# A stack of four graph layers on one core: another order of the steady loop, with fill and drain written out

**Profile.** The page is one execution under the profiler, slowest core; times in us unless marked ns, Lnnn a source line. Parts: engine busy times, 40 slices in busy tenths (PEclk is TensorE's granted clock), DMA queues, the critical chain, the costliest instruction groups (busy, mean ns, idle before and its releaser), DMA issues.

```text
span 1140.5 us, 27652 instructions
## 1 busy us (share of the span) xinstructions
PE 1080.0 (95%) x8816; PEld 992.6 (87%) x8816; DVE 939.6 (82%) x3795; ACT 755.8 (66%) x2381; POOL 445.8 (39%) x746
## 2 busy tenths in 40 slices
PE   4497999999999999999999999999999999999994
PEld 4487999999999999999999999999999999999883
DVE  2667888888888888888888888888888888888763
ACT  2364777766667766666777766677766666777662
POOL 1453334443443444344333444433434344333211
PEclk8698999999999999999999999999999999999997
DMA  6111011111111111111111111111111111100000
GB/s 221 56 40 40 30 39 47 37 42 43 47 33 41 40 38 42 42 47 38 38 38 46 35 42 46 44 32 39 46 38 41 43 47 38 29 24 21 15 15 18
DMA packets 53674, 48.46 MB, mean 42 GB/s; under 512 B 13328, under 2 KB 49040, under 8 KB 53648
## 3 DMA queue, kind: packets, MB, share of 16 engines
q1 hardware_dynamic: 53648, 48.14, 14.2%
HBM read 39.73 MB, written 8.39 MB: 42 GB/s over the span
## 4 chain that ended last, share of the span: by engine, by line
PE 90%; DVE 5%; ACT 2%; issue 1%; DMA 0%; POOL 0%; SPq 0%; ACTq 0%; DVEq 0%; POOLq 0%
PE bank L416 23%; PE bank L418 22%; PE bank L417 22%; PE bank L519 5%; PE bank L535 5%; PE bank L526 5%; PE bank L487 4%; PE bank L637 2%; PE bank L655 1%; PE bank L687 1%; DMA work<-in_L_gnn_W 0%; DVE stats_k L1178 0%; DVE ksum L1159 0%; DVE msum L1053 0%; DVE h_k L1174 0%
## 5 line engine op out<-in xcount | busy, mean ns | idle before, releaser
L715 ACT ACTIVATE work<-bank 128x512 f32<-128x512 f32 x256 | 144.5, 622 | 9.5 <-PE bank L526 8.2
L416 PE MATMUL bank<-xT_h_hi,Wqkv_hi 128*128 128x256 f32 x512 | 149.8, 293 | 0.0
L418 PE MATMUL bank<-xT_h_hi,Wqkv_lo 128*128 128x256 f32 x512 | 144.1, 281 | 0.0
L417 PE MATMUL bank<-xT_h_lo,Wqkv_hi 128*128 128x256 f32 x512 | 143.9, 281 | 0.0
L388 POOL TENSOR_TENSOR ap<-ae,adj1T 128x256 f32<-128x256 f32 x32 | 23.6, 736 | 227.5 <-ACT ae L842 227.5
L782 ACT ACTIVATE work<-bank 128x512 f32<-128x512 f32 x32 | 19.2, 601 | 124.5 <-PE bank L418 124.5
L416 PE MATMUL bank<-Wy_hi,xT_k_hi 128*128 128x258 f32 (+1 forms) x256 | 94.5, 369 | 3.7 <-DVE xT_k_lo L988 1.5
L416 PEld LDWEIGHTS bank<-xT_h_hi,Wqkv_hi 128*128 128x128 f32 x512 | 96.6, 189 | 0.4 <-DVE xT_h_lo L1104 0.2
L417 PEld LDWEIGHTS bank<-xT_h_lo,Wqkv_hi 128*128 128x128 f32 x512 | 96.6, 189 | 0.0
L418 PEld LDWEIGHTS bank<-xT_h_hi,Wqkv_lo 128*128 128x128 f32 x512 | 96.5, 188 | 0.0
L418 PE MATMUL bank<-Wy_hi,xT_k_lo 128*128 128x258 f32 (+1 forms) x256 | 88.4, 345 | 0.0
(11 more groups left out here) (213 smaller groups left out, 4034.3 us busy)
## 6 DMA issues: line engine op xcount, KB each, us to landing
x0T<-in_x_T SPq DMA_DIRECT2D x32, 256.0 KB, 2.6
x<-in_x SPq DMA_DIRECT2D x32, 256.0 KB, 2.7
adj<-in_adj_rows SPq DMA_DIRECT2D x64, 128.0 KB, 2.0
out<-y SPq DMA_DIRECT2D x32, 256.0 KB, 2.2
adj0T<-in_adj_T SPq DMA_DIRECT2D x32, 128.0 KB, 2.2
adj1T<-in_adj_T SPq DMA_DIRECT2D x32, 128.0 KB, 2.0
work<-in_L_gnn_W_qkv SPq DMA_DIRECT2D x1, 1536.0 KB, 9.9
mrow<-in_nodemask SPq DMA_DIRECT2D x32, 32.0 KB, 2.4
```

The source lines that it names most:

```text
L416: pe.matmul(o, lhs[0], rhs[0], start=first, stop=False, skip_group_check=skip)
L417: pe.matmul(o, lhs[0], rhs[1], start=False, stop=False, skip_group_check=skip)
L418: return pe.matmul(o, lhs[1], rhs[0], start=False, stop=last, skip_group_check=skip)
L715: return act.activation(dst, src, ACT.Copy)
```

**Timings so far.**

- time, median of 3 runs: 1143.49 us (1141.51 to 1143.96)
- the profiled execution's own time: 1142.3 us
- its span: 1140.5 us
- PE busy: 1080.0 us, 95%
- PE weight loads busy: 992.6 us, 87%
- DVE busy: 939.6 us, 82%
- ACT busy: 755.8 us, 66%
- POOL busy: 445.8 us, 39%
- PE busy in 120 to 1000 us: 880.0 of 880 us
- PE's share of the chain that ended last: 90% (DVE 5%, ACT 2%)

**Task.**

```python
m: out = relu(concat(x, adj @ x / max(deg, eps)) @ W.T)
a: w = adj * exp((x Wq.T + bq)(x Wk.T + bk).T); out = (w / rowsum(w)) @ (x Wv.T + bv)
h: 8 heads of 64: attn = softmax(q k.T / 8) * 0.33 + 0.33 * adj + 0.33 * exp(-adj)   # under a node mask
   out = concat(attn @ v) @ W_out + b_out
k: trans = normalised adj * exp(leaky_relu(sj + si + ab))
   out = relu(x W0 + trans x W1 + trans trans x W2 + biases)
x = layernorm(x + layer(x))      # after each of the four
```

**Change tried.** Each operation keeps its arithmetic. The list of a step is replaced by a body for every operation (do_...) and three written sequences for each engine: a run-in, a loop body, and a run-out, in which each operation names its pair. TensorE's loop now covers 25 iterations, its lags reach 5, and waits stand in the sequence beside the operations or in their bodies. In the loop body the float32 groups stand in four runs in place of seven, and the run-in and run-out have orders of their own. Banks are dealt out anew. In the set-up the low parts of the head and hop weights move from DVE to POOL, the weights' preparation is split into smaller pieces placed along the run-in, and two one-column products become one of two columns.

```diff
-    "tensor": {0: """mW0 mW1 mA0 mA1""",
-        1: """aXT aG aS aV""",
-        2: """aPV1 aPV0 x2T k0""",
-        3: """k1 q0 q1 S1 S0 v1 v0 T11 T10 T00 T01 PV1 PV0 out1 out0""",
-        4: """kXT y20 y21 ksj y011 y010 kT Ty0 Ty1 TT0 TT1"""},
...
+BANK = {
+    "m0": 3, "m1": 4, "aXT": 5, "aG": 0, "aV": 5, "aS": 1, "aPV0": 2, "aPV1": 1, "x2T": 1, "k0": 7, "k1": 0, "q0": 3,
+    "q1": 5, "v0": 1, "v1": 6, "Se0": 5, "So0": 7, "Se1": 3, "So1": 4, "T00": 0, "T01": 6, "T10": 6, "T11": 6, "PV0": 0,
+    "PV1": 6, "out": 3, "kXT": 2, "y20": 1, "y21": 2, "y010": 2, "y011": 7, "ksj": 1, "kT": 6,
...
-        def program(engine, name, step, setup=None):
-
-            prologue = DEPTH[name] + 1
-            for t in range(prologue):
-                step(t)
-                if t == 0 and setup:
-                    setup()
-            with engine.Fori(prologue, pairs) as t:
-                step(t)
-            for t in range(pairs, pairs + DEPTH[name]):
-                step(t)
-
...
+            def low(pair, src, index, after):
+                pool.wait_ge(S["weights_hi"], WEIGHT[after])
+                return pool.tensor_tensor(pair[1][index], src, as_f32(pair[0][index]), ALU.subtract)
+
+            def loQ():
+                low(Wqkv, wqkv_in[:, :, 0], (every, every, 0), "hiQ").then_inc(S["weights_pool"], 1)
...
@@ -420,28 +403,35 @@
             def part(pair, *index):
                 return tuple(q[index] for q in pair)
 
-            def products_A():
-
+            def before(op, n, step=1):
+                if not isinstance(n, int) or n > 1:
...
-                def claim(product):
-
-                    names = [name for name, _ in PRODUCTS]
-                    i, ago = names.index(product), 0
-                    while not isinstance(t, int) or ago <= t:
-                        i -= 1
-                        if i < 0:
-                            i, ago = len(names) - 1, ago + 1
-                        former = names[i]
-                        op, readers = CLAIMED[former]
-                        if BANK[former] == BANK[product] and active(op, t - ago):
-                            for r in readers.split():
-                                pe.wait_ge(S[r], t - ago - LAG[op] + 1)
-                            return
-
...
-                if on("aXT"):
-                    claim("aXT")
-                    weights("aXT", "a")
-                    pe.wait_ge(S["mN"], n("aXT"))
-                    transposes("aXT", x1).then_inc(S["aXT"], 1)
...
+            def do_aXT(n):
+                transposes("aXT", x1).then_inc(S["aXT"], 1)
...
+            def do_T11(n):
+                pe.wait_ge(S["M11"], n)
+                heads_transpose(1, 1).then_inc(S["T11"], 1)
...
+            pRow(); pe.wait_ge(S["weights_lo"], WEIGHT["loM"]); do_mW1(1); pe.wait_ge(S["weights_lo"], WEIGHT["loM"]); do_mW0(1)
+            pCol(); pe.wait_ge(S["mAlo"], 1); do_mA1(1); do_mA0(1); pA(); pe.wait_ge(S["mH1"], 1); pe.wait_ge(S["mXlo"], 2)
+            do_mW0(2); do_mW1(2); pe.wait_ge(S["ident"], 3); pe.wait_ge(S["mL0"], 2); do_aXT(1); do_mA0(2); do_mA1(2)
+            pe.wait_ge(S["weights_lo"], WEIGHT["loP"]); do_aG(1); pe.wait_ge(S["weights_lo"], WEIGHT["loV"])
+            pe.wait_ge(S["aXf"], 1); do_aV(1); pe.wait_ge(S["mH1"], 2); do_mW1(3); pe.wait_ge(S["aGT"], 1); do_aS(1); do_mW0(3)
+            pe.wait_ge(S["mAlo"], 3); do_mA1(3); do_mA0(3); pe.wait_ge(S["aPlo"], 1); do_aPV1(1); do_aPV0(1); do_aXT(2)
+            pe.wait_ge(S["mH1"], 3); do_mW1(4); do_mW0(4); do_aG(2); pe.wait_ge(S["mAlo"], 4); do_mA1(4); do_x2T(1)
+            pe.wait_ge(S["aXf"], 2); do_aV(2); do_mA0(4); pe.wait_ge(S["hXlo"], 1); pe.wait_ge(S["aGT"], 2); do_aS(2)
+            pe.wait_ge(S["weights_pool"], WEIGHT["loK"]); do_k1(1); pe.wait_ge(S["weights_pool"], WEIGHT["loK"]); do_k0(1)
+            pe.wait_ge(S["weights_pool"], WEIGHT["loQ"]); pe.wait_ge(S["aVlo"], 2); do_q1(1)
...
+            with pe.Fori(7, pairs) as t:
+                pe.wait_ge(S["ev1"], t - 4); do_T10(t - 4); pe.wait_ge(S["aXf"], t - 2); do_aV(t - 2); do_mA0(t); do_mA1(t)
+                do_k0(t - 3); pe.wait_ge(S["aGT"], t - 2); do_k1(t - 3); do_aS(t - 2); pe.wait_ge(S["eT10"], t - 4); do_T01(t - 4)
+                do_kXT(t - 5); pe.wait_ge(S["aVlo"], t - 2); do_q1(t - 3); pe.wait_ge(S["mH1"], t); do_q0(t - 3)
+                pe.wait_ge(S["aEx"], t - 2); do_y20(t - 5); do_y21(t - 5); pe.wait_ge(S["eT01"], t - 4); do_T11(t - 4)
+                do_S0(t - 3); do_S1(t - 3); do_T00(t - 4); do_ksj(t - 5); do_PV1(t - 4); do_PV0(t - 4)
+                pe.wait_ge(S["kylo1"], t - 5); do_aPV0(t - 2); pe.wait_ge(S["x01"], t - 3); do_y011(t - 5)
+                pe.wait_ge(S["kz"], t - 5); do_aPV1(t - 2); pe.wait_ge(S["x11"], t - 3); do_mW1(t + 1); do_out1(t - 4)
+                do_out0(t - 4); do_kT(t - 5); do_aXT(t - 1); pe.wait_ge(S["aH1"], t - 2); do_y010(t - 5); do_v0(t - 3)
+                do_Ty1(t - 5); do_Ty0(t - 5); do_v1(t - 3); do_mW0(t + 1); do_aG(t - 1); do_TT1(t - 5); do_TT0(t - 5)
+                pe.wait_ge(S["ev0"], t - 3); do_x2T(t - 2)
...
+            do_kXT(31); pe.wait_ge(S["eT10"], 32); pe.wait_ge(S["kXlo"], 31); do_T01(32); pe.wait_ge(S["kXlo"], 31); do_y21(31)
+            do_y20(31); pe.wait_ge(S["eT01"], 32); do_T11(32); do_PV0(32); do_PV1(32); do_ksj(31); do_y011(31); do_out1(32)
+            do_out0(32); do_kT(31); do_y010(31); do_Ty1(31); do_Ty0(31); do_TT1(31); do_TT0(31); do_kXT(32); do_y20(32)
+            do_y21(32); do_ksj(32); do_y011(32); do_kT(32); do_y010(32); do_Ty1(32); do_Ty0(32); do_TT1(32); do_TT0(32)
...
+            with dve.Fori(7, pairs) as t:
+                do_mN(t - 1); do_hN(t - 5); do_aVlo(t - 2); do_mH1(t); do_M00(t - 4); do_kXlo(t - 5); do_M11(t - 4); do_mH2(t)
+                do_kylo0(t - 5); do_ks(t - 5); do_kylo1(t - 5); do_x01(t - 3); do_x11(t - 3); do_x00(t - 3); do_x10(t - 3)
+                do_kE(t - 5); do_olo1(t - 4); do_olo0(t - 4); do_kW(t - 5); do_aH1(t - 2); do_M01(t - 3); do_hH1(t - 4)
+                do_kTlo(t - 5); do_aH2(t - 2); do_aXlo(t - 1); do_M10(t - 3); do_k1lo1(t - 5); do_k1lo0(t - 5); do_aN(t - 2)
+                do_hH2(t - 4); do_mL1(t + 1); do_aR(t - 1); do_mL0(t + 1); do_kH1(t - 5); do_hXlo(t - 2); do_kH2(t - 5)
```

More of the change, by code:

```diff
@@ L96, in build @@
+def build(nc, x, xt, adj, adjt, mask, maskT, wm, wq, wk, wvT, bv, columns, wqkv, wout, bout, wkvT, kab, wk3, bk3_rows, out):
     pairs = x.shape[0] // G
-    def active(op, t):
-        return not isinstance(t, int) or 0 <= t - LAG[op] < pairs
     with ExitStack() as ctx:
@@ L710, in _, with transposes, node_part, mean_weights @@
-            program(pe, "tensor", step)
+            def transposes(name, src):
+                b = bank_of(name).rearrange("p (c g n) -> p c g n", c=C, g=G)
+                for c in range(C):
+                    for g in range(G):
+                        mm = pe.transpose(b[:, c, g], src[:, g, c * 128:(c + 1) * 128], ident[:])
+                return mm
+            def node_part(s, c, g):
+                return part(xT[s], slice(None), c, slice(g * N, (g + 1) * N))
+            def mean_weights(g):
+                for c in range(C):
+                    mm = product3(bank_of(f"m{g}")[:], node_part("m", c, g), part(Wm, every, c), c == 0, c == C - 1)
+                return mm
@@ new lines, in heads_scores, with heads_transpose @@
+            def heads_scores(g):
+                for m in range(HEADS // 2):
+                    for odd, b in ((0, bank_of(f"Se{g}")), (1, bank_of(f"So{g}"))):
+                        rows = slice(64 * odd, 64 * odd + 64)
+                        mm = pe.matmul(b[:, m * N:(m + 1) * N], qT[rows, m, g * N:(g + 1) * N],
+                                       kT[rows, m, g * N:(g + 1) * N], start=True, stop=True)
+                return mm
+            def heads_transpose(g, i):
+                for m in range(4):
+                    mm = pe.transpose(bank_of(f"T{g}{i}")[:, m * N:(m + 1) * N], hs[:, g, 4 * i + m], ident[:])
+                return mm
@@ new lines, in heads_values, with heads_out @@
+            def heads_values(g):
+                b = bank_of(f"PV{g}")
+                for m in range(HEADS // 2):
+                    for odd in range(2):
+                        h = 2 * m + odd
+                        mm = pe.matmul(b[64 * odd:64 * odd + 64, m * N:(m + 1) * N],
+                                       hv[:, g, h * DH:(h + 1) * DH], pT[:, g, 4 * odd + m],
+                                       start=True, stop=True)
+                return mm
+            def heads_out(g):
+                for m in range(INNER // 128):
+                    mm = product3(bank_of("out")[:, g * D:(g + 1) * D], part(oT, every, g, m), part(Wo, every, m),
+                                  m == 0, m == INNER // 128 - 1)
+                return mm
@@ new lines, in hop_two, with hops_zero_one, hop @@
+            def hop_two(g):
+                for c in range(C):
```

(189 more changed lines are left out.)

1497 lines of the change are left out of this document (659 added, 838 removed), and 10 rows, old and new, of tables (CLAIMED, PRODUCTS).

**Predicted.** TensorE was taken to bound the kernel, with idle time at the ends of the span. The terms summed as 1143.5 - 2 + 2 - 20 - 4 = about 1119 us, range 1099 to 1138.

**After the run.** The kernel now needs 0.84% more time.

The changed kernel is slower: 1152.77 us, median of 4 runs (1151.53 to 1154.45), against 1143.59 us (1141.51 to 1143.96) for the kernel before beside it. The ratio is 1.0084, with a 95% interval of 1.0066 to 1.0101, so 9.2 us were lost where 24 were forecast to be gained. The profiled execution took 1153.88 us, with a span of 1151.8 us against 1140.5.

The account below looks back on a forecast made before the run.

Parts of the forecast that it names:

- PE bounds the kernel, and its float32 runs have hardly a price of their own: Steady part: TensorE is busy without a gap from 120 to 1000 us; a float32 run's fixed price is at most 0.05 us.
- The term of -2 us: Steady loop: three float32 runs fewer in each of 25 iterations save 0 to 4 us, taken as 2.
- The tighter chains hand back 2 us: New loop: tighter chains, such as one bank for three head transposes, may cost 2 us in waits.
- The run-in gives 20 us back: First 120 us: weaving several pairs' work fills TensorE's gaps and betters its clock, 20 us back of 27 and some 18 idle.
- The run-out gives 4 us back: Last 20.5 us, with 10.5 idle: one pair's hop chain stays, but 4 us come back earlier where two pairs drain together.
- Slower, if the loop doesn't keep PE full: Loop body: a 1.2 us wait per iteration costs 30 us, giving about 1149 us; slower by over 0.2% had chance 0.11.

**Why the prediction was wrong.**

Forecast were 1119 us (1099 to 1138) and a gain; measured were 1152.8 us against 1143.6, a ratio of 1.0084 (1.0066 to 1.0101).

**The main cause: the written run-out makes PE wait.** With that part alone put back to a plain repetition of the loop body, the operations without a pair left out, the kernel took 1145.4 us, 7.4 us less. Between 1000 and 1090 us PE idles 8.4 us in the written order and 1.0 in the plain one. Three of the waits, 4.25 us together, were followed to a line. In each, PE's written order swaps two products of which only one raises a semaphore, so that DVE's next sum has to wait for a later operation of PE that it doesn't read; DVE idles 2.53, 2.64 and 3.11 us, and PE then waits 1.40, 1.45 and 1.40 us for the result or for the bank that DVE frees. That the remaining waits come from the order in the same way is argued, not shown, and none was taken out alone.

**The second cause: one operation of DVE meets one of POOL in the loop.** In the new order DVE's residual sum of layer k starts 0.04 us behind a POOL subtraction and takes 1.86 us instead of 0.73. DVE is then late with the low part of layer k's input, and PE waits 0.2 us for it in each of 25 iterations (33.16 us against 32.96 before). With only the POOL subtraction moved elsewhere the sum took 0.75 us, an iteration 32.90 us, and the kernel 1146.7 us, 6.1 less. With a block of head transposes put into PE's gap instead, the sum stayed slow (834 ns per instruction over the span, as in the changed kernel with 832) but PE no longer waited there, and the kernel took 1147.5 us. Moving DVE's low part one place forward instead made it 1160.2 us, as the operation pushed back then met another one of POOL's. The transposes in the gap and the plain run-out together gave 1139.1 us, 0.3% under the kernel before: the two losses are independent, and together they hid all that the change had to give.

The steps of the prediction, one by one:

- *PE bounds the kernel, and its float32 runs have hardly a price of their own, 0.05 us at most.* Right. A run of six float32 transposes takes 0.66 us, 0.11 each, as runs of four and eight did. Without the waits an iteration is 32.85 to 32.90 us with four or five runs, against 32.96 with seven; 0.1 us for two runs fewer is 0.05 for one. The term of -2 us was sound.
- *The tighter chains hand back 2 us.* This step was of the right kind and too small: waits in the loop hand back 5 to 6. It was also looked for in the wrong place. Not the bank that three head transposes share made PE wait, but DVE, which is 83% busy and has little slack for a blocked microsecond.
- *The run-in gives 20 us back.* This step failed, and it makes half of the forecast's error. Its reading of the early stretch was right: between 20 and 60 us PE's idle time fell from 19.6 to 8.8 us and the granted clock rose from 0.57 and 0.74 to 0.69 and 0.91. But the step took this for gained, and much of it was given back: between 60 and 200 us PE idles 13.4 us where it idled 7.8, waiting up to 2.3 us at a time for results of DVE, ACT and POOL. Counted by work done, 56.7 us were lost by the loop's entry before and 52.4 after, and 1.6 more in the loop's first iteration: a gain of 2.7 us, not 20. A plain run-in in its place idled more early and less late, 21.3 us in 20 to 200 against 22.2, and cost 2.2 us more with the written run-out behind it and 1.3 with the plain one, both within the runs' intervals. So the written order is worth little by either measure. Whether another order could fill the later waits stays open.
- *The run-out gives 4 us back.* This step had the wrong sign. It expected gaps to be filled where two pairs drain together, and put the waits that a written order adds at nothing. They cost more: 30.0 us are lost there against 20.8 before, and 7.4 us come back with the plain order.
- *Slower, if the loop doesn't keep PE full.* The way was named, at 1.2 us an iteration, and a slower kernel had a chance of 0.11; it came true at 0.2 us. That its 1149 us lie near the measured 1152.8 is luck: they were made of 30 us lost in the loop and 24 gained at the ends, and the ends lost 6.5 us together.

The spans add up: -2.7 us in the run-in with the loop's first iteration, +4.8 in the steady loop, +9.2 in the run-out are the 11.3 by which the profiled spans differ. No cost of the pipeline's greater depth shows: with both ends plain, and the loop's wait still in, the kernel took 1146.7 us.

**What to carry to other kernels.**

When several engines each run a written order, price a change of order on every engine: which instructions of DVE and POOL will now overlap, and which waits in one engine's sequence name an operation that it reads nothing of. Where only the second of two products raises a semaphore, swapping the two moves the wait of their reader to a later operation. Gaps filled early in a run-in count only if the work done by the loop's entry is ahead; compare that, not the idle time of the first stretch. A run-out that repeats the loop body with operations left out is a strong base, and a written one should be timed against it alone.

**What the runs showed of the hardware.**

- A DVE SCALAR_TENSOR_TENSOR with two inputs in SBUF, 0.73 to 0.75 us for two of 128x256, took 1.86 us when POOL's TENSOR_TENSOR of 1.29 us had begun 0.04 us before it; four of 128x128 took 1.62 instead of 1.14 us beside a POOL instruction of 0.75 us. In both cases POOL's instruction kept its usual length. PE paid 0.2 us in each iteration for the first meeting, and 0.4 where both happened. An engine that is 41% busy cost the one that bounds the kernel 6 us.
- Idle time by modelled matmul spans hides short waits: of the 0.2 us in front of layer k's products no line marks anything, and they show only in the distance between two starts, 0.32 us where 0.12 is the step.
